# One order of steps for each engine, and cross-attention exponentials that read PSUM head by head, in a two-block decoder

## The chip, the cores and the metric

The kernel runs on one core of a Trainium2 chip. The metric is the device time of one execution in microseconds (us), the median of several runs. The engines are PE (matrix products; PEld is its loading of weights), DVE (vector), ACT (activation functions), POOL (general) and SP (which issues the transfers). Each takes its own instructions in order; they meet at semaphores.

## The reference

The input x is 32 sequences of 128 tokens of width 128, in float32; the context is 32 x 77 x 128. Two decoder blocks follow each other, each of three sublayers, and after each sublayer comes a layer norm of the sum:

```python
x = _layernorm(x + _L0_attn_ref(x, ...))           # causal attention, 16 heads of 8, ALiBi bias
x = _layernorm(x + _L0_xattn_ref(x, ctx, ctx, ...)) # cross-attention over 77 keys
x = _layernorm(x + _L0_ffn_ref(x, ...))            # 8 experts, all computed, the best 2 mixed
x = _layernorm(x + _L1_attn_ref(x, ...))           # linear attention (elu + 1)
x = _layernorm(x + _L1_xattn_ref(ctx, ctx, x, ...)) # 5 sampled places for each head
x = _layernorm(x + _L1_ffn_ref(x, ...))            # a spiking hidden layer, 5 steps
```

The part that the change rewrites is the softmax of the cross-attention:

```python
attn = jnp.einsum('bhqd,bhkd->bhqk', q, k) * SCALE
attn = jax.nn.softmax(attn, axis=-1)
x = jnp.einsum('bhqk,bhkd->bhqd', attn, v)
```

## The kernel before, in words

The 32 sequences are 8 groups of 4. The first block of a group is its x half, the second block its y half. A pipeline of two halves runs them: in the first round the x half of group 0 alone, then seven full rounds in which the x half of group n stands beside the y half of group n - 1, then the y half of the last group alone. A list, ORDER, made by `schedule()`, says in what order the steps of both halves come in a round, and every engine walks the same list (`run`), each doing its own part of a step and skipping steps in which it has none. x steps are named ("a1", i) for the first attention, ("a2", i) for the second, ("m", i) for the experts; y steps have names such as "norm4", ("place", k), ("head", h), ("score", q), ("mix", q), "uT", "y6", and the table says behind which x step each of them stands.

An attention is 16 chunks (4 sequences x 4 groups of 4 heads), spread over 22 steps. In the second attention, in step i: PE computes the scores S(i) of one chunk into PSUM bank i % 2, then transposes the probabilities of chunk i - 4 (PT, line 503) and multiplies those of i - 5 by the values (PV). DVE in step i takes chunk i - 1: a maximum over the keys of each head into mx (L976), a wait on itself, and the subtraction of it from PSUM into the tile Pq (L977), which frees the bank. ACT takes chunk i - 2: one exponential of 4 x 77 columns within Pq (L699), then copies PT(i - 4) to SBUF (L688), and after every fourth chunk the product with the values (pv, L715). POOL prepares masked keys (L841) two steps ahead, once S(i - 4) is written. DVE divides by the sum (L984, L985) and adds the residual.

In the first attention DVE adds a bias into Pq, takes the maximum, and POOL subtracts it (L868). A sublayer ends with a norm: DVE's moments into mv, POOL's inverse deviation (vare, then rs, L831 and L833), DVE's normalization (L955). Both halves use the same tiles mv, vare and rs.

The y half's sampled attention goes by heads. For head h, DVE turns loaded rows into a one-hot matrix (hit, L1268); PE gathers with 60 small matmuls (one step later in the table); DVE weights the result (L1175) into a ring of four, and POOL adds pairs (L894), which frees the ring. After every four heads `score` and later `mix` run on DVE, with one exponential on ACT between them (L773). "c5T", "y5", "norm5", "xT5", "h6", "square", "y6" and ("spikes", k) follow beside the experts; ("tab", b) builds the tables for the next y half (L1042 and after it).

An expert is four products of 128x512 (w_fc), four GELUs on ACT (L750), and 32 matmuls with w_proj; DVE accumulates (L1078).

Of the kernel before, what the change touches and what calls it, by code (L numbers as in the profile page):

```python
# [14 lines left out]
P = 128  # L15
# [5 lines left out]
B = 4  # L21
# [14 lines left out]
CHAIN = (55, 75)  # L36
# [99 lines left out]
def schedule():  # L136

    after = {  # L140
# [6 lines left out]
        ("a2", 7): [("head", 5)], ("a2", 8): [("head", 6), ("mix", 0)], ("a2", 9): [("head", 7)],  # L147
        ("a2", 11): [("head", 8)], ("a2", 12): [("head", 9), ("score", 1)], ("a2", 13): [("head", 10)],
        ("a2", 14): [("mix", 1)], ("a2", 15): [("head", 11)], ("a2", 16): [("head", 12)],
        ("a2", 18): [("head", 13), ("score", 2)], ("a2", 19): [("mix", 2)], ("a2", 20): [("head", 14)],  # L150
        ("a2", LAST): [("head", 15)],
        "xT2": [("head", 16)], ("m", 0): [("score", 3)], ("m", 1): [("mix", 3)], ("m", 3): ["c5T"],
        ("m", 4): ["y5", "norm5"], ("m", 5): ["norm5b"], ("m", 6): ["xT5"], ("m", 7): ["h6"],
        ("m", 8): ["square", "y6", ("spikes", 0), ("spikes", 1)], ("m", 9): [("spikes", 2)],
        ("m", 10): [("spikes", 3)], ("m", 12): [("spikes", 4)], ("m", 13): ["out"],
    }
    beside = {
        "gates": ["gate_exp", "gate_shares"], ("m", 1): [("tab", 0)], ("m", 6): [("tab", 1)], ("m", 7): [("tab", 2)],
        ("m", 11): [("tab", 3)],
    }  # L160
    steps = ["load", "xT0", "prep1"] + [("a1", i) for i in range(NATT)]
    steps += ["kv2", "xT1", "prep2"] + [("a2", i) for i in range(NATT)]
    steps += ["xT2", "gates"] + [("m", i) for i in range(2 * NE + 2)] + ["end"]
    order = []
    for x in steps:
        order += [("x", x)] + [("x", b) for b in beside.get(x, [])] + [("y", y) for y in after.get(x, [])]
    return order


ORDER = schedule()  # L170


def decoder(nc, a, out):
    NB = a["x"].shape[0]
    G = NB // B
    with ExitStack() as ctx:  # L176
# [41 lines left out]
        def run(eng, first, second):  # L218

            def both(gx, gy):  # L220
                for half, step in ORDER:
# [49 lines left out]
        masked = sb("masked", [P, NB])  # L271
# [35 lines left out]
        mv = sb("mv", [P, B, 2])  # L307
        pause = sb("pause", [P, 1])
        vare = sb("vare", [P, B])
        rs = sb("rs", [P, B])  # L310
# [27 lines left out]

        e4, t4, k4 = area(0, [2, T]), area(2 * T, [2, T]), area(4 * T, [B, D])
# [23 lines left out]
        max_ready = signal("row_maxima_ready", NCHUNK)  # L363
        shifted = signal("scores_shifted", NCHUNK)
        probs = signal("probabilities_ready", 2 * NCHUNK)
# [34 lines left out]
        def _(sp):  # L400
# [52 lines left out]
            run(sp, first, second)  # L453
# [3 lines left out]
        def _(pe):  # L457
# [25 lines left out]
            def attention(g, s, i):  # L483
# [198 lines left out]
            run(pe, first, second)  # L682

        @block.scalar
        def _(act):
# [4 lines left out]
            def attention(g, s, i):  # L690
                nk = (P, NKEY)[s - 1]
                if 2 <= i < NCHUNK + 2:

                    k = i - 2
                    if s == 1:
                        act.wait_ge(shifted.sem, shifted.at(g, k + 1))
                    else:
                        act.wait_ge(em(("S", s, k)), product_read(g, ("S", s, k)))
                    act.activation(Pq[:, k % 4, :, 0:nk], Pq[:, k % 4, :, 0:nk], ACT.Exp).then_inc(probs.sem, 1)  # L699
# [83 lines left out]
            run(act, first, second)  # L783

        @block.gpsimd
        def _(pool):
# [42 lines left out]
            def inverse_deviation(g, var, done, n):  # L829
# [15 lines left out]
            def first(g, step):  # L845
# [15 lines left out]
                elif step[0] in ("a1", "a2"):  # L861
# [13 lines left out]
                    if i == LAST:  # L875
                        inverse_deviation(g, var_ready, rs_ready, s)
                elif step == "end":
                    inverse_deviation(g, var_ready, rs_ready, 3)

            def second(g, step):  # L880
                if step in ("norm4b", "norm5b", "out"):
                    inverse_deviation(g, var2_ready, rs2_ready, {"norm4b": 1, "norm5b": 2, "out": 3}[step])
# [16 lines left out]
            run(pool, first, second)  # L899

        @block.vector
        def _(dve):
# [38 lines left out]
            def moments(g, src, done, n):  # L941
# [5 lines left out]
                for b in range(B):  # L947
                    m = dve.bn_aggr(mv[:, b, :], stats[:, b, :])  # L948
                m.then_inc(done.sem, 1)

            def normalize(g, src, dst, ready, scaled, n):

                dve.wait_ge(scaled.sem, scaled.at(g, 2 * n))
                for b in range(B):
# [4 lines left out]
            def attention(g, s, i):  # L959
                nk = (P, NKEY)[s - 1]  # L960
                if 1 <= i < NCHUNK + 1:
# [4 lines left out]
                    if k >= 4:  # L966
                        dve.wait_ge(wr(("PT", s, k - 4)), product_done(g, ("PT", s, k - 4)))
# [323 lines left out]
            run(dve, first, second)  # L1291
# [73 lines left out]
```

## Time and profile before

| what | value |
|---|---|
| median of 3 runs | 1969.22 us (1968.28 to 1971.03) |
| profiled execution | 1952.85 us |
| its span, first to last instruction | 1951.0 us |
| mean granted TensorE clock | 0.898 of full |
| PE, PEld, DVE busy | 1589.1, 1231.8, 1406.8 us |
| ACT, POOL busy | 668.6, 641.3 us |
| HBM read, written | 64.73 MB, 2.75 MB |

The busy times are sums over the span; a share under 100% on all engines says that each waits at times for another, and where it waits is read from the stretches and the waits below. The profiled execution is shorter than the median of the runs by 0.8%.

### The profile page before, as it was taken

Reading aid. Unit: us, or ns where it says so; the run is one execution under the profiler, and the core shown is the slowest. Engines: PE = TensorE matmul, PEld = TensorE weight load, DVE = VectorE, ACT = ScalarE, POOL = GpSimd, SP = SyncE. Lnnn points to the kernel's source line nnn. Section 1 sums busy time; section 2 is a strip of 40 time slices with the busy share of each in tenths; the row PEclk is TensorE's granted clock in tenths of the full one; section 3 lists DMA queues with packets and bytes.
Section 4 is the critical chain, followed back from the end, with each engine's and each line's share of the span. In section 5 each row is a group of like instructions: output and inputs, shape, how many; then the busy total and the mean of one; then the engine's idle time right before and its main releaser. Section 6 shows DMA issues by size and latency. Waiting matters only on the chain. (4 is left out here: it accounts for less than half of the span.)

```text
span 1951.0 us, 38505 instructions
## 1 busy us (share of the span) xinstructions
PE 1589.1 (81%) x15488; PEld 1231.8 (63%) x15488; DVE 1406.8 (72%) x3223; ACT 668.6 (34%) x1367; POOL 641.3 (33%) x914
## 2 busy tenths in 40 slices
PE   6779877997879979798798987899787987879353
PEld 4656667666666657676585666766576765767242
DVE  4534878678786778767786687867878677876585
ACT  4433422434233433334333343243423343333100
POOL 7301633034420544106431164304442063410031
PEclk9889978999789978899898998899878997989756
DMA  6000021000310012000220002100031001200040
GB/s 201 1 1 1 1 79 61 1 15 1 96 44 1 15 34 88 18 1 15 61 78 1 15 1 88 52 1 15 15 90 35 1 15 36 86 18 7 0 138 6
DMA packets 27558, 69.94 MB, mean 36 GB/s; under 512 B 3160, under 2 KB 14456, under 8 KB 27000
## 3 DMA queue, kind: packets, MB, share of 16 engines
q1 hardware_dynamic: 27384, 67.49, 11.3%
q8 instruction: 125, 2.05, 0.4%
q14 instruction: 49, 0.40, 0.1%
HBM read 64.73 MB, written 2.75 MB: 35 GB/s over the span
## 5 line engine op out<-in xcount | busy, mean ns | idle before, releaser
L459 PE MATMUL ps<-KM,qT 128*128 128x308 f32 (+1 forms) x512 | 244.0, 569 | 64.3 <-DVE Pq L977 37.2
L459 PE MATMUL ps<-pt,VM 96*128 96x128 f32 (+1 forms) x2048 | 290.5, 290 | 4.1 <-issue 4.1
L459 PEld LDWEIGHTS ps<-pt,VM 96*128 96x128 f32 (+1 forms) x2048 | 268.2, 205 | 7.6 <-issue 5.5
L894 POOL TENSOR_TENSOR scratch<-scratch 128x160 f32<-128x160 f32 x256 | 144.5, 578 | 383.0 <-DVE scratch L1175 382.2
L831 POOL TENSOR_TENSOR vare<-mv,power 128x4 f32<-128x4 f32 x48 | 9.7, 202 | 775.8 <-DVE mv L948 775.8
L459 PE MATMUL ps<-xT,w_fc 128*128 128x512 f32 x512 | 241.9, 611 | 25.2 <-ACT hT L750 25.2
L459 PEld LDWEIGHTS ps<-w_proj,hT 128*128 128x128 f32 x2048 | 235.9, 192 | 16.3 <-issue 16.3
L699 ACT ACTIVATE Pq<-Pq 128x512 f32<-128x512 f32 (+1 forms) x256 | 140.1, 547 | 304.3 <-POOL Pq L868 159.5
L459 PEld LDWEIGHTS ps<-tab,hit 80*128 80x128 bf16 x7680 | 215.0, 98 | 39.8 <-DVE hit L1268 22.5
L459 PE MATMUL ps<-tab,hit 80*128 80x32 bf16 x7680 | 216.6, 180 | 27.6 <-DVE hit L1268 20.3
L459 PE MATMUL ps<-w_proj,hT 128*128 128x128 f32 x2048 | 237.8, 275 | 0.0
L841 POOL TENSOR_TENSOR KM<-kT,early 128x512 f32<-128x512 f32 (+1 forms) x256 | 227.3, 897 | 16.8 <-PE ps L459 10.6
L750 ACT ACTIVATE hT<-ps 128x512 f32<-128x512 f32 x256 | 151.3, 597 | 233.2 <-PE ps L459 233.0
L503 PEld LDWEIGHTS ps<-early,Pq 128*77 128x77 f32 (+1 forms) x1024 | 128.6, 150 | 138.7 <-ACT Pq L699 70.7
L688 ACT COPY pt<-ps 128x512 f32<-128x512 f32 (+1 forms) x256 | 148.4, 580 | 187.2 <-PE ps L503 185.5
L503 PE MATMUL ps<-early,Pq 128*77 128x128 f32 (+1 forms) x1024 | 165.2, 286 | 53.9 <-ACT pt L688 39.3
L868 POOL TENSOR_TENSOR Pq<-Pq,mx 128x512 f32<-128x512 f32 x128 | 139.4, 1089 | 116.9 <-DVE mx L973 116.8
L459 PEld LDWEIGHTS ps<-xT,w_fc 128*128 128x128 f32 x512 | 86.9, 194 | 141.4 <-ACT hT L750 100.9
L459 PEld LDWEIGHTS ps<-KM,qT 128*128 128x128 f32 x512 | 86.7, 206 | 107.2 <-issue 65.3
L1175 DVE TENSOR_TENSOR scratch<-ps,w 128x320 f32<-128x320 f32 x256 | 117.1, 482 | 44.9 <-PE ps L459 44.6
L1078 DVE SCALAR_TENSOR_TENSOR xb<-ps,gw,xb 128x128 f32<-128x128 f32 x224 | 63.0, 344 | 95.0 <-PE ps L459 94.8
L1268 DVE TENSOR_SCALAR hit<-hit,keys 80x2560 bf16<-80x2560 bf16 x128 | 121.5, 949 | 9.0 <-DMA hit<-u_rows 8.9
(158 smaller groups left out, 2156.4 us busy)
## 6 DMA issues: line engine op xcount, KB each, us to landing
hit<-u_rows SPq DMA_DIRECT2D x128, 400.0 KB, 3.5
xin<-in_x_dram SPq DMA_DIRECT2D x8, 256.0 KB, 3.0
w_fc<-in_L_ffn_fc_w_dram SPq DMA_DIRECT2D x1, 2048.0 KB, 17.6
out_dram<-xs SPq DMA_DIRECT2D x16, 128.0 KB, 1.8
late<-in_late_dram SPq DMA_DIRECT2D x1, 1453.0 KB, 11.1
ctxin<-in_ctx_dram SPq DMA_DIRECT2D x8, 154.0 KB
hT<-in_mask_BxS_if_dram SPq DMA_DIRECT2D x1, 1232.0 KB, 13.0
bias<-in_c_bias_dram SPq DMA_DIRECT2D x1, 1024.0 KB, 8.0
```

Source lines behind the costliest of these rows:

```text
L459: return pe.matmul(o, lhsT, rhs, start=start, stop=stop)
L503: m = pe.transpose(ap(("PT", s, k))[0:nk, n * P:(n + 1) * P], Pq[:, k % 4, n, 0:nk], ident[:, :])
L688: act.copy(dst, ap(name) if src is None else src).then_inc(em(name), 1)
L699: act.activation(Pq[:, k % 4, :, 0:nk], Pq[:, k % 4, :, 0:nk], ACT.Exp).then_inc(probs.sem, 1)
L750: act.activation(hT[:, e % 2, c, :], ap(name), ACT.Gelu).then_inc(em(name), 1)
L831: pool.tensor_tensor(vare[:, :], mv[:, :, 1], power[:, 1, :], ALU.add).then_inc(done.sem, 1)
L841: pool.tensor_tensor(KM[:, i % 4, :, 0:nk], spread_rows(kT[:, b * nk:(b + 1) * nk], HC), headmask[:, c * HC:(c + 1) * HC].unsqueeze(2).bro ...
L868: pool.tensor_tensor(Pq[:, k % 4, :, :], Pq[:, k % 4, :, :], mx[:, k % 4, :].unsqueeze(2).broadcast_to([P, HC, P]), ALU.subtract)\
L894: pool.tensor_tensor(kvs[:, h % HH, 2 * p:2 * p + 2, :, :].rearrange("q b n e -> q (b n) e"), gwt[:, k % 4, :, :, 0, :].rearrange("q b n e ...
L1078: m = dve.scalar_tensor_tensor(out=ys[:, b, :], in0=ap(name)[:, b * P:(b + 1) * P], scalar=gw[:, b, e:e + 1], in1=(ys if e else xs)[:, b, ...
L1175: dve.tensor_tensor(gwt[:, k % 4, :, :, :, :].rearrange("q t n s e -> q t (n s) e"), src, bc(w, 2 * E), ALU.mult).then_inc(em(name), 1)
L1268: dve.tensor_scalar(rows, rows, keyrow[0:NR, 0:1], None, ALU.is_equal)\
```

## The change

The one table becomes five, one for each engine (`BEHIND`), and `order_of(engine)` builds the list that this engine walks. The x steps keep their order on every engine; a y step or a ("tab", b) can now stand behind different x steps on different engines. Most y steps move by one to three x steps. Among the moves on DVE: norm4 from behind a1 step 8 to behind 10 with norm4b behind 11; place(1) from 15 to 16, place(2) from 16 to 18 beside place(3); mix(1) from a2 step 14 to 16; mix(2) from a2 step 19 to behind step 2 of the experts, together with head 16, score(3) and mix(3); the first table from step 1 to step 6 of the experts. PE's head 15 goes from behind the last a2 step to behind step 20, its head 16 from behind xT2 to behind the gates. ACT's mix(3) goes from expert step 1 to 2. POOL's head 1 stands behind a2 step 7, heads 2 to 6 behind step 8.

In the second attention DVE now makes the negated maximum alone. ACT reads the scores from PSUM, one exponential for each of the four heads with the column of mx as its bias, and frees the bank. max_ready counts both attentions; probs only the first. The halves get mv, vare and rs of their own, and masked moves into the scratch area.

```diff
-ORDER = schedule()
+def order_of(engine):
+    steps, beside = schedule()
+    after = BEHIND[engine]
     order = []
     for x in steps:
-        order += [("x", x)] + [("x", b) for b in beside.get(x, [])] + [("y", y) for y in after.get(x, [])]
+        for own in [x] + beside.get(x, []):
+            order.append(("x", own))
+            order += [("x" if step[0] == "tab" else "y", step) for step in after.get(own, [])]
     return order
...
+    "act": {
+        "prep1": ["xT3", "kv4"], ("a1", 12): ["xT4", "q5"], ("a1", 21): ["uT"], ("a2", 9): [("mix", 0)],
+        ("a2", 14): [("mix", 1)], ("a2", 19): [("mix", 2)], ("m", 2): [("mix", 3)], ("m", 6): ["c5T"], ("m", 9): [
+           "xT5", "h6"],
+    },
+    "pool": {
+        ("a1", 0): ["xT3"], ("a1", 10): ["norm4b"], ("a1", 14): ["xT4"], ("a2", 7): [("head", 1)], ("a2", 8): [
+           ("head", 2), ("head", 3), ("head", 4), ("head", 5), ("head", 6)], ("a2", 11): [("head", 7)], ("a2", 12): [
+           ("head", 8)], ("a2", 14): [("head", 9)], ("a2", 15): [("head", 10), ("head", 11)], ("a2", 18): [
+           ("head", 12)], ("a2", 19): [("head", 13), ("head", 14)], ("a2", 21): [("head", 15), ("head", 16)],
+        ("m", 4): ["norm5b"], ("m", 10): ["out"],
+    },
+    "dve": {
+        "load": ["xT3"], ("a1", 2): ["elu"], ("a1", 3): ["kvmask"], ("a1", 5): [("ratio", 0)], ("a1", 8): [
+           ("ratio", 1)], ("a1", 10): ["norm4"], ("a1", 11): ["norm4b"], ("a1", 14): ["scale5", ("place", 0)],
+        ("a1", 16): [("place", 1)], ("a1", 18): [("place", 2), ("place", 3)], "kv2": [("head", 0)], ("a2", 2): [
+           ("head", 1)], ("a2", 3): [("head", 2)], ("a2", 5): [("head", 3)], ("a2", 6): [("head", 4), ("head", 5)],
+        ("a2", 7): [("score", 0), ("head", 6)], ("a2", 9): [("head", 7)], ("a2", 10): [("mix", 0)], ("a2", 11): [
+           ("head", 8), ("head", 9)], ("a2", 12): [("score", 1), ("head", 10)], ("a2", 13): [("head", 11)],
+        ("a2", 14): [("head", 12)], ("a2", 16): [("mix", 1)], ("a2", 17): [("score", 2), ("head", 13)], ("a2", 19): [
+           ("head", 14)], ("a2", 21): [("head", 15)], ("m", 2): [("mix", 2), ("head", 16), ("score", 3), ("mix", 3)],
+        ("m", 6): [("tab", 0)], ("m", 7): ["norm5", ("tab", 1)], ("m", 8): ["norm5b", "square"], ("m", 9): [
+           ("tab", 2)], ("m", 10): [("spikes", 0), ("spikes", 1)], ("m", 11): [("spikes", 2)], ("m", 12): [
+           ("spikes", 3), ("spikes", 4)], ("m", 13): ["out", ("tab", 3)],
+    },
...
@@ def attention on PE
-                    pe.wait_ge(probs.sem, probs.at(g, (s - 1) * NCHUNK + k + 1))
+                    if s == 1:
+                        pe.wait_ge(probs.sem, probs.at(g, k + 1))
+                    else:
+                        pe.wait_ge(em(("S", s, k)), product_read(g, ("S", s, k)))
...
@@ def attention on ACT
                     else:
-                        act.wait_ge(em(("S", s, k)), product_read(g, ("S", s, k)))
-                    act.activation(Pq[:, k % 4, :, 0:nk], Pq[:, k % 4, :, 0:nk], ACT.Exp).then_inc(probs.sem, 1)
+                        name = ("S", s, k)
+                        if k >= 4:
+                            act.wait_ge(wr(("PT", s, k - 4)), product_done(g, ("PT", s, k - 4)))
+                        act.wait_ge(max_ready.sem, max_ready.at(g, NCHUNK + k + 1))
+                        for n in range(HC):
+                            m = act.activation(Pq[:, k % 4, n, 0:nk], ap(name)[:, n * nk:(n + 1) * nk], ACT.Exp,
+                                               bias=mx[:, k % 4, n:n + 1])
+                        m.then_inc(em(name), 1)
...
@@ def attention on DVE
                     else:
-                        link(g, dve.tensor_reduce(mx[:, k % 4, :], src, AX, ALU.max))
-                        dve.tensor_tensor(Pq[:, k % 4, :, 0:nk], src, bc(mx[:, k % 4, :], nk), ALU.subtract)\
-                           .then_inc(em(name), 1)
+                        dve.tensor_reduce(mx[:, k % 4, :], src, AX, ALU.max, negate=True)\
+                           .then_inc(max_ready.sem, 1)
```

## Rows read from the trace of the kernel before

**Rows 1.** The page, part 1: busy us (share of the span) xinstructions, by engine.

```profile
PE 1589.1 (81%) x15488; PEld 1231.8 (63%) x15488; DVE 1406.8 (72%) x3223; ACT 668.6 (34%) x1367; POOL 641.3 (33%) x914
```

**Rows 2.** Busy us by stretch: length, PE, PEld, DVE, ACT, POOL; clock, DMA, GB/s.

```profile
1114.00:1190.70 76.70, 59.26 (x334) 43.11 (x332) 62.09 (x121) 33.38 (x71) 47.39 (x58) 0.92 0.09 23
1190.70:1267.10 76.40, 64.20 (x1205) 58.46 (x1206) 64.88 (x140) 22.94 (x56) 29.16 (x51) 0.88 0.21 67
1267.10:1342.60 75.50, 71.41 (x399) 50.10 (x399) 48.97 (x142) 27.41 (x45) 2.43 (x4) 0.99 0.03 10
...
1809.00:1951.00 142.00, 60.16 (x1088) 49.00 (x1088) 90.87 (x205) 11.29 (x23) 28.98 (x41) 0.59 0.17 50
```

**Rows 3.** Groups by line and shape: busy us, mean ns | idle before, releaser.

```profile
L977 DVE TENSOR_TENSOR Pq<-ps,mx 128x308 f32<-128x308 f32 x128 | 61.4, 480 | 4.4
...
L688 ACT COPY yo<-ps 128x128 f32<-128x128 f32 x48 | 12.4, 258 | 33.1 <-PE ps L459 32.3
...
L761 ACT ACTIVATE scratch<-ps 128x256 f32<-128x256 f32 x32 | 10.6, 388 | 1.6 <-PE ps L459 1.6
...
L768 ACT ACTIVATE qT<-ps,late 128x512 f32<-128x512 f32 x8 | 5.5, 687 | 2.3 <-PE ps L459 2.2
...
L739 ACT ACTIVATE qT<-ps 128x512 f32<-128x512 f32 x8 | 4.8, 597 | 16.5 <-PE ps L459 16.5
```

**Rows 4.** Timeline, full round, first two experts: start us, us, engine line op.

```profile
1276.38 1.09 ACT L750 ACTIVATE hT<-ps 128x512 f32<-128x512 f32 x2
...
1277.03 1.99 PE L459 MATMUL ps<-xT,w_fc 128*128 128x512 f32 x4 [1.60 <-ACT hT L750]
...
1278.85 3.73 PE L459 MATMUL ps<-w_proj,hT 128*128 128x128 f32 x32
```

**Rows 5.** Timeline, x-only round, second attention, steps 7 and 8.

```profile
84.61 0.30 PEld L459 LDWEIGHTS ps<-KM,qT 128*128 128x128 f32 x2
...
84.98 0.62 PEld L503 LDWEIGHTS ps<-early,Pq 128*77 128x77 f32 x4
...
85.87 0.58 ACT L688 COPY pt<-ps 77x512 f32<-77x512 f32 x1 [0.90 <-PE ps L503]
...
86.46 0.30 PEld L459 LDWEIGHTS ps<-KM,qT 128*128 128x128 f32 x2
...
88.62 1.08 ACT L715 COPY pv<-ps 64x128 f32<-64x128 f32 x4 [0.31 <-PE ps L459]
```

**Rows 6.** Timeline, full round, end of the second attention.

```profile
1252.11 0.23 DVE L1193 TENSOR_REDUCE scratch<-scratch 128x16 f32<-128x80 f32 x1 [0.34 <-ACT scratch L773]
...
1253.80 1.46 DVE L1200 TENSOR_REDUCE o<-scratch 128x32 f32<-128x160 f32 x4
...
1256.27 0.29 DVE L985 TENSOR_TENSOR oT<-pv,rden 128x128 f32<-128x128 f32 x1
...
1256.62 0.49 PE L459 MATMUL ps<-late,oT 128*128 128x128 f32 x2 [2.79 <-DVE oT L985]
```

**Rows 7.** Busy time from S(4) to S(15), second attention, full and x-only.

```profile
1199.89:1238.27 38.38, 33.68 (x577) 30.55 (x574) 34.17 (x68) 13.65 (x34) 17.73 (x31) 0.96 0.28 90
79.04:101.17 22.13, 21.35 (x150) 18.25 (x150) 13.77 (x29) 13.31 (x32) 7.42 (x13) 0.98 0.00 1
```

**Rows 8.** Timeline, full round, weight loads of step 7 with a head.

```profile
1207.78 0.30 PEld L459 LDWEIGHTS ps<-KM,qT 128*128 128x128 f32 x2
...
1209.63 1.66 PEld L459 LDWEIGHTS ps<-tab,hit 80*128 80x128 bf16 x60
...
1211.23 0.30 PEld L459 LDWEIGHTS ps<-KM,qT 128*128 128x128 f32 x2
```

**Rows 9.** Waits, second attention of the full round: us in total, times, longest.

```profile
PE ps L459 <- DVE Pq L977: 4.7, 4, 1.7
```

**Rows 10.** Timeline of DVE, first attention of the full round.

```profile
1149.48 1.83 DVE L955 TENSOR_SCALAR xs<-xb,mv,rs 128x128 f32<-128x128 f32 x4 [2.41 <-POOL rs L833]
...
1180.74 0.95 DVE L984 RECIPROCAL rden<-pv 128x128 f32<-128x128 f32 x1 [2.10 <-ACT pv L715]
```

More of the change, by code:

```diff
@@ L35 @@
 START = (0, 0)
-CHAIN = (55, 75)
+CHAIN = (39, 75)
 PACKS = {
@@ L136, in schedule @@
 def schedule():
-    after = {
[6 rows of a table removed]
[L147 to L156, printed above, removed]
     beside = {
-        "gates": ["gate_exp", "gate_shares"], ("m", 1): [("tab", 0)], ("m", 6): [("tab", 1)], ("m", 7): [("tab", 2)],
-        ("m", 11): [("tab", 3)],
+        "gates": ["gate_exp", "gate_shares"],
     }
@@ new lines @@
+BEHIND = {
+    "sp": {
+        "load": ["xT3"], ("a1", 7): ["uT"], ("a1", 8): [("head", 0)], ("a1", 14): [("head", 1)], ("a1", 15): [
+           ("head", 2)], "xT1": [("head", 3)], ("a2", 4): [("head", 4)], ("a2", 6): [("head", 5)], ("a2", 17): [
+           ("head", 6), ("head", 7), ("head", 8), ("head", 9), ("head", 10)], ("a2", 19): [("head", 11),
+           ("head", 12)], ("m", 1): [("head", 13), ("head", 14), ("head", 15)], ("m", 11): ["out"],
+    },
[5 rows of a table added]
+           ("head", 9)], ("a2", 12): [("head", 10)], ("a2", 13): [("head", 11)], ("a2", 14): [("head", 12)],
+        ("a2", 16): [("head", 13)], ("a2", 20): [("head", 14), ("head", 15)], "gate_shares": [("head", 16)],
+        ("m", 1): [("tab", 0)], ("m", 6): ["c5T"], ("m", 7): [("tab", 1), "y5"], ("m", 9): ["xT5", ("tab", 2), "h6"],
+        ("m", 10): ["y6"], ("m", 14): [("tab", 3)],
+    },
[10 more added lines that the diff above has]
+        ("m", 4): ["norm5b"], ("m", 10): ["out"],
+    },
+    "dve": {
[3 rows of a table added]
+           ("head", 1)], ("a2", 3): [("head", 2)], ("a2", 5): [("head", 3)], ("a2", 6): [("head", 4), ("head", 5)],
[6 more added lines that the diff above has]
+           ("spikes", 3), ("spikes", 4)], ("m", 13): ["out", ("tab", 3)],
+    },
+}
@@ L173, in decoder @@
+ORDER = order_of("pe")
 def decoder(nc, a, out):
@@ L216, in ap, with run @@
             return ps[:, banks.bank(name), :]
-        def run(eng, first, second):
+        def run(eng, name, first, second):
+            order = order_of(name)
             def both(gx, gy):
-                for half, step in ORDER:
+                for half, step in order:
                     if half == "x" and gx is not None:
@@ L306, in decoder @@
         stats = sb("stats", [P, B, 6])
-        mv = sb("mv", [P, B, 2])
+        mv_of = {half: sb(f"mv_{half}", [P, B, 2]) for half in "xy"}
         pause = sb("pause", [P, 1])
-        vare = sb("vare", [P, B])
-        rs = sb("rs", [P, B])
+        vare_of = {half: sb(f"vare_{half}", [P, B]) for half in "xy"}
+        rs_of = {half: sb(f"rs_{half}", [P, B]) for half in "xy"}
         power = sb("power", [P, 2, B])
@@ L451, in second @@
                         sp.dma_start(group(out, g, P, b, B // 2), xs2[:, b:b + B // 2, :]).then_inc(stored.sem, 16)
-            run(sp, first, second)
+            run(sp, "sp", first, second)
             sp.wait_ge(stored.sem, stored.at((0, G - 1), 32))
@@ L681, in _ @@
             pe.wait_ge(w_loaded, 16 * NLOAD[0])
-            run(pe, first, second)
+            run(pe, "pe", first, second)
         @block.scalar
@@ L782, in _ @@
             act.wait_ge(prepared, 3)
-            run(act, first, second)
+            run(act, "act", first, second)
         @block.gpsimd
@@ L827, in values, with inverse_deviation @@
                 m.then_inc(vm_ready.sem, 1)
-            def inverse_deviation(g, var, done, n):
+            def inverse_deviation(g, half, var, done, n):
+                mv, vare, rs = mv_of[half], vare_of[half], rs_of[half]
                 pool.wait_ge(var.sem, var.at(g, n))
@@ L897, in second @@
                                            ALU.add).then_inc(kvs_ready.sem, 1)
-            run(pool, first, second)
+            run(pool, "pool", first, second)
         @block.vector
@@ L953, in normalize @@
                 dve.wait_ge(scaled.sem, scaled.at(g, 2 * n))
+                mv, rs = mv_of[half_now[0]], rs_of[half_now[0]]
                 for b in range(B):
@@ L1289, in second @@
                     assert links["y"] == CHAIN[1], links
-            run(dve, first, second)
+            run(dve, "dve", first, second)
 def constants():
```

20 lines of the change are left out of this document (12 added, 8 removed), and 11 rows, old and new, of tables (BEHIND, after).

## The prediction

> **What bounds the kernel now.** Read the page first: PE is busy for 81% of the span, DVE for 72%, ACT for 34% [rows 1]. No engine is full, so the question is where PE stands still. The view by stretches answers it (its first three rows are the stages of one full round, the last is the y-only round). One full round (an x half of one group beside a y half of the group before) takes about 228.6 us and there are seven of them; one x-only round comes first, one y-only round last. In the full round the stretch of the first attention is 76.7 long with PE busy 59.3 and DVE 62.1; that of the second is 76.4 with 64.2 and 64.9; the experts take 75.5 with PE busy 71.4 and DVE only 49.0 [rows 2]. So the experts are bound by PE, and in both attentions PE and DVE take turns at being late: PE idles 17.4 + 12.2 + 4.1 = 33.7 us a round. The y-only round is 142.0 long with PE busy 60.2 and DVE 90.9 [rows 2], a chain through DVE. Whatever the change is worth must come out of those 33.7 us, or be lost in the rounds where one half runs alone.
>
> **The subtraction that leaves DVE.** In each of the 16 chunks of the second attention DVE makes a maximum and a subtraction, the latter 480 ns [rows 3]. It goes, with the wait between them: about 0.5 x 16 = 8 us of DVE a group. DVE has no slack in that stretch, so this is real, but only as far as PE waits for it.
>
> **What ACT gets.** One exponential of 128x308 becomes four of 128x77 that read PSUM, each with a column of the tile mx as bias. No such instruction is in the trace. The nearest row is the copy of 128x128 out of PSUM, 258 ns; a column costs (597 - 388) / 256 = 0.82 ns, so 77 columns come to 258 - 42 = 216. A bias read from memory costs 687 - 597 = 90 ns. Four of 306 are 1.22 us [rows 3]. Two activations in a row took 1.09 us where one takes 0.60, so each pair overlaps by 0.1 [rows 3, 4] and the four take 0.92; I take 0.96, a little more because they read and write other tiles than those. Bounds: below, no price for the bias, 4 x 216 - 300 = 0.56 us; above, the form of 256 columns with a bias and no overlap, 4 x (388 + 90) = 1.91 us.
>
> The 90 ns for the bias is what the Trainium skill also states (ScalarE: Activation LUTs, under What ACT_TABLE_LOAD costs): a pointer operand adds 93 ns, an ACTIVATE with such a bias takes 280 ns and 0.833 ns a column, neighbours overlap by 93 ns. By that page the four would take an estimated 1.10 us instead of 0.96, which would make the first round 1.5 us longer and leave the rest as it is.
>
> **The new loop.** The subtraction freed the bank of scores; now the last exponential does. PE in step i issues the scores S(i), then the transposes PT(i-4); ACT in step i does the exponentials of i-2, then the copy of PT(i-4). S(i+1) needs the bank of S(i-1), which ACT frees only behind the copy of PT(i-4), which needs PE's transposes behind S(i). That closes a loop: S(i) to PT 0.37, PT to the start of its copy 0.89, copy 0.58, exponentials 0.96 [rows 5], and 0.06 from another engine's end to PE's start, as from DVE's product at 1256.56 to PE at 1256.62 [rows 6]: 2.86 us a step. Where a group's pv is copied (steps 8 and 12 are those with scores behind them) ACT must also wait for PV: from S(8) at 86.46 to the four copies at 88.62 it is 2.16, and 2.16 + 1.08 + 0.96 + 0.06 = 4.26 us [rows 5].
>
> In the x-only round the 11 steps from S(4) to S(15) take 22.13 us, 2.01 each, with PE busy 21.35 [rows 7]. They will take 9 x 2.86 + 2 x 4.26 = 34.3: **12 us lost**, once. With the bounds of the four exponentials it is 8 to 23.
>
> In a full round a step that also has a head's gather on PE is 3.45 us of PE work, from 1207.78 to 1211.23; S, PT and PV are 1.85 of it and the 60 small matmuls 1.60 [rows 8]. The loop of 2.86 hides under it. What shows: step 10, which has no head, 2.86 - 1.85 = 1.0; steps 8 and 12, 4.26 - 3.45 = 0.8 each: 2.6 us a round. Against it, PE waited 4.7 us for the subtraction in this stretch, all of which goes [rows 9], less what the maximum alone would still cost. Gain so far 2 us a round at best; I take 1.
>
> **The order, second attention.** DVE's mix(2) moves from step 19 to behind step 2 of the experts, with score(3), mix(3) and head 16. mix(2) runs from 1252.11 to 1255.26, 3.15 us, right ahead of the last reciprocal, and PE waits 2.79 us for that reciprocal's product [rows 6]. mix(1) moves later into that tail and head 12 earlier out of it, about as much as each other. From S(15) at 1238.27 [rows 7] to that product's use at 1256.62 it is 18.4 us; DVE's load there falls by 3.15 for the mix and 0.5 for the last subtraction. Worth 3.65 on DVE; PE has one gather more (1.6) to do ahead of the last projection, so 2. Second attention in sum: 3 us a round, between -1 and 6.
>
> **The order, first attention.** norm4b follows norm4 by one step instead of two, and POOL's part stands behind its step 10 directly. The wait of 2.41 us that DVE has there today (POOL is queued behind a later chunk) gets shorter, since POOL comes to it earlier and DVE has one chunk's work ahead of it: gain 1 to 2.4. place(2) and place(3) both come after step 18, so that DVE has work while it now waits 2.10 us for the copy of pv [rows 10]. DVE's sum of work stays. Sum 3.5 if all of it reaches PE; since PE idles elsewhere in that stretch, I take 2, between 0 and 4. The separate mv, vare and rs for each half cost nothing, and nor does SP's order: its queue has no x step in these places. The memory of the sums of the mask goes into scratch before its first use.
>
> **The order, experts.** ACT's mix(3) comes between the GELUs of the first and second expert today: table load, exponential, table load, and PE waits 1.60 us for the GELU behind them [rows 4]. It moves behind those of step m2, where PE has 3.73 us of the first expert's output products to do. Gain 1.6 of PE, the bound here. c5T, y5, xT5 and y6 go one to three steps back; they are waits of ACT and DVE today, not PE's. The block that DVE gets behind m2 (two mixes of 3.15 us, a score, a head's weights) delays the first expert's accumulation by little, since an expert is 75.5 / 8 = 9.4 us and only the bank of expert 0 hangs on it. I take 1 us, between 0 and 2.
>
> **Sum.** Seven rounds x (3 + 2 + 1) = 42 gained, 12 lost in the x-only round, the y-only round as it is (its order of work on DVE is nearly the old one): -30. The profiled execution took 1952.9 us (span 1951.0, 1.9 around it), the median of the runs is 1969.2, 0.8% more. 1952.9 - 30 is 1.5% less; on the median that is **1940 us**.
>
> **Rivals.**
> 1. *As summed*, gains of 3 to 8 us a round, first round +8 to +16: 7 x 8 - 8 = 48 and 7 x 3 - 16 = 5 gained, 1921 to 1964. Chance 0.52. For it: the waits above have named ends. Against it: each is one place, and the next late engine may be close.
> 2. *More*: with DVE relieved in both attentions nearly half of the 33.7 us goes, 12 us a round: 7 x 12 - 12 = 72, 1897. For it: DVE's load falls from 64.9 to about 53 in the second attention [rows 2]. Against it: the chains at each norm stay, and nothing in the change shortens them. Chance 0.13.
> 3. *ACT's exponentials set the pace, slower*. It decides from the point where four of them take 1.55 us (3.45 - 1.90 for the rest of the loop), about 390 ns each. At the upper bound of 1.91 the loop is 3.81, the two pv steps 5.2: against 3.45, 8 x 0.36 + 2 x 1.75 + 1.95 = 8.3 us a round and 23 in the first. With the gains without ACT's price (6 + 2.6 a round): 7 x (8.3 - 8.6) + 23 = +21, 1990. Against it: three times the columns. Chance 0.13.
> 4. *A new wait through POOL, about even or slower*. In POOL's order head 1 stands behind step 7 of the second attention, whose mask waits for S(5), and heads 2 to 6 behind step 8. DVE's weights of head 3 (step 5) and head 4 (step 6) need those sums for their ring of four. If DVE is held 2 to 3 us there and the rounds lose it again, with the moved gains halved: 7 x (3 - 2.5) = 3.5 gained against 12 lost, 8.5 slower, 1978; with half of that wait 1969. For it: POOL takes its queue in order, and PE's steps gate it. Against it: POOL is busy only 29.2 of the 76.4 us [rows 2], and DVE has lost work there. Chance 0.17.
> 5. *Nothing*: the subtraction was hidden and moved waits come back elsewhere. The first round's loss is then met by little: within 0.2%. Chance 0.05.
>
> A thing between these: the granted clock. In the y-only round, with PE busy 42%, it is 0.59; the full attentions show 0.92 and 0.88, the experts 0.99 [rows 2]. In the x-only loop PE would be busy for 21 of 34 us; if the clock falls there, S and PT in the loop lengthen and the first round loses some 4 us more. It is in the range.
>
> **Numbers.** A change of 0.2% (4 us) is about what a measurement of this kernel can tell from none. Range: the lower end lies between cases 1 and 2, 1910; the upper takes in case 4 and stops short of case 3, 1982. The first case alone is 1921 to 1964. Case 4 gives 0.05 to faster, 0.03 to same and 0.09 to slower. So faster 0.52 + 0.13 + 0.05 = 0.70, same 0.05 + 0.03 = 0.08, slower 0.13 + 0.09 = 0.22.
>
> **What the profile after would show.** The exponentials of 128x77 at 280 to 330 ns, four in about 1 us. S(4) to S(15) of the x-only round near 34 us with PE waiting for ACT, not DVE. No wait of PE for a subtraction; the wait for the last reciprocal's product below 1 us. No table load between the first two experts that PE waits for. DVE busy near 1407 - 64 = 1343 us. A full round near 222.6. The prediction is wrong if the exponentials take 400 ns or more, if POOL's sums hold DVE, or if PE's idle time a round stays above 30 us.

## The result and the profile after

The changed kernel takes 1873.1 us (median of 4 runs, 1868.9 to 1879.1) against 1970.1 for the kernel before: a ratio of 0.951, 95% interval 0.948 to 0.954. That is 97 us or 4.9% faster; 30 us had been forecast, and 1910 was the lower end of the range. Of the 97 us the two profiled executions show 76 (1952.85 to 1876.99), since the one of before ran 17 us under its median and that of the changed kernel 4 us over its own. The executions of the kernel before that took about 1970 us show a mean granted clock of 0.886 to 0.892, the profiled one 0.898.

The page of the changed kernel, part 1, to be read against [rows 1]:

```profile
span 1875.2 us, 38855 instructions
## 1 busy us (share of the span) xinstructions
PE 1589.1 (85%) x15488; PEld 1227.0 (65%) x15488; DVE 1352.3 (72%) x3095; ACT 726.9 (39%) x1751; POOL 641.6 (34%) x914
```

PE is busy for exactly as long as before, 1589.1 us. In this pair of executions the whole gain is idle time of PE: 361.9 us before, 286.1 now. DVE gave up 54 us, ACT took on 58.

Busy time by stretch in the changed kernel: the three stages of one full round, S(4) to S(15) of the x-only round, and the y-only round (columns as in [rows 2]):

```profile
1076.02:1149.82 73.80, 60.76 (x334) 43.91 (x332) 61.92 (x121) 33.15 (x72) 47.06 (x58) 0.90 0.10 24
1149.82:1220.47 70.65, 62.31 (x1152) 56.68 (x1153) 53.77 (x115) 30.26 (x104) 28.52 (x48) 0.89 0.24 72
1220.47:1294.48 74.01, 73.14 (x458) 51.69 (x455) 52.93 (x152) 27.50 (x45) 3.44 (x6) 0.98 0.04 10
79.76:116.90 37.14, 26.76 (x150) 21.94 (x151) 8.17 (x16) 18.47 (x65) 6.96 (x13) 0.86 0.00 0
...
1733.50:1875.20 141.70, 61.27 (x1088) 50.17 (x1088) 90.01 (x203) 11.23 (x23) 29.05 (x40) 0.58 0.18 50
```

The full round is 218.5 us where that of [rows 2] is 228.6; before, four of the six full rounds whose start and end the landmarks give took 232 to 233, and the means of the six are 231.1 and 218.2: 13 us a round. The second attention fell by 5.8 us in this pair, the first by 2.9, the experts by 1.5. The y-only round did not move (142.0 to 141.7). In the x-only round the stretch of [rows 7] grew from 22.13 to 37.14.

The loop through ACT can be read from the timeline of the x-only round (start us, us, engine, line); the step that begins with the first of these rows lies where the clock was low:

```profile
83.61 0.50 PEld L495 LDWEIGHTS ps<-KM,qT 128*128 128x128 f32 x2 [1.98 <-issue]
...
87.45 0.30 PEld L495 LDWEIGHTS ps<-KM,qT 128*128 128x128 f32 x2 [0.37 <-issue]
...
88.71 0.58 ACT L727 COPY pt<-ps 77x512 f32<-77x512 f32 x1 [1.37 <-PE ps L542]
89.19 0.96 ACT L743 ACTIVATE Pq<-ps,mx 128x77 f32<-128x77 f32 x4
...
90.27 0.30 PEld L495 LDWEIGHTS ps<-KM,qT 128*128 128x128 f32 x2 [0.89 <-issue]
```

From S to S it is 2.82 us (87.45 to 90.27), and 3.84 (83.61 to 87.45) where PE's loads took 0.50 instead of 0.30. The 11 steps of the stretch are six of 2.82, three of 3.84 and the two with a copy of pv, 4.34 each.

Groups by line and shape of the changed kernel, the exponentials and the scores:

```profile
L743 ACT ACTIVATE Pq<-ps,mx 128x77 f32<-128x77 f32 x512 | 123.8, 325 | 31.2 <-DVE mx L1026 30.2
...
L495 PE MATMUL ps<-KM,qT 128*128 128x308 f32 x256 | 109.4, 525 | 31.7 <-ACT Pq L743 25.3 <-ACT qT L785 5.5
```

And the waits over the whole span: first the kernel before, then the changed one (us in total, times, longest):

```profile
PE ps L464 <- DVE xs L955: 48.6, 19, 5.1
...
PE ps L459 <- DVE oT L985: 42.7, 23, 2.8
...
PE ps L459 <- DVE Pq L977: 37.2, 33, 1.8
...
PE ps L459 <- ACT hT L750: 25.2, 15, 2.1
...
PE ps L646 <- DVE scratch L1162: 12.7, 1, 12.7
```

```profile
PE ps L500 <- DVE xs L1003: 73.0, 26, 5.1
...
DVE scratch L1224 <- PE ps L495: 34.1, 58, 1.8
...
PE ps L685 <- DVE scratch L1211: 31.2, 8, 12.4
...
DVE scratch L1224 <- POOL scratch L941: 27.1, 14, 2.6
...
PE ps L495 <- ACT Pq L743: 25.3, 34, 2.3
...
PE ps L495 <- DVE oT L1034: 15.0, 16, 2.5
...
PE ps L495 <- ACT hT L796: 0.8, 1, 0.8
```

The wait for DVE's subtraction is gone, the wait for the divided output fell by two thirds, the wait for the GELU behind the table switch vanished. New are PE's wait for the exponentials (11.7 of the 25.3 us in the x-only round) and DVE's wait for POOL's sums. Two other waits of PE grew: the one for the normalized rows (xs) from 48.6 to 73.0, and the one for DVE's last place step ahead of uT from 12.7 to 31.2, now in every round that has it and 2.7 us in each full one. So a part of what the orders took away came back elsewhere, and the gain is what is left.

### The profile page after: what moved, and what is told of

Same layout as the page of the kernel before. It is cut to its first block and busy times, and to the rows that moved or that the text cites. A ratio compares the mean times of both kernels' runs of the same rounds, so it can differ in the third digit from the quotient of the medians.

```text
span 1875.2 us, 38855 instructions
## 1 busy us (share of the span) xinstructions
PE 1589.1 (85%) x15488; PEld 1227.0 (65%) x15488; DVE 1352.3 (72%) x3095; ACT 726.9 (39%) x1751; POOL 641.6 (34%) x914
## 5 line engine op out<-in xcount | busy, mean ns | idle before, releaser
L495 PE MATMUL ps<-pt,VM 96*128 96x128 f32 (+1 forms) x2048 | 277.0, 281 | 3.6 <-issue 3.6
L495 PE MATMUL ps<-KM,qT 128*128 128x308 f32 (+1 forms) x512 | 248.3, 579 | 35.3 <-ACT Pq L743 25.3
L495 PEld LDWEIGHTS ps<-pt,VM 96*128 96x128 f32 (+1 forms) x2048 | 255.5, 196 | 7.1 <-issue 6.9
L941 POOL TENSOR_TENSOR scratch<-scratch 128x160 f32<-128x160 f32 x256 | 152.9, 618 | 285.4 <-DVE scratch L1224 284.5
L495 PEld LDWEIGHTS ps<-w_proj,hT 128*128 128x128 f32 x2048 | 236.4, 192 | 16.9 <-issue 12.9
L542 PE MATMUL ps<-early,Pq 128*77 128x128 f32 (+1 forms) x1024 | 160.6, 281 | 24.5 <-ACT pt L727 13.5
L915 POOL TENSOR_TENSOR Pq<-Pq,mx 128x512 f32<-128x512 f32 x128 | 135.1, 1056 | 73.5 <-DVE mx L1023 73.3
L878 POOL TENSOR_TENSOR vare_y<-mv_y,power 128x4 f32<-128x4 f32 x24 | 4.9, 203 | 440.7 <-DVE mv_y L995 440.7
L743 ACT ACTIVATE Pq<-ps,mx 128x77 f32<-128x77 f32 x512 | 123.8, 325 | 31.2 <-DVE mx L1026 30.2
L1317 DVE TENSOR_SCALAR hit<-hit,keys 80x2560 bf16<-80x2560 bf16 x128 | 128.1, 1000 | 8.4 <-DMA hit<-u_rows 8.3
```

Source lines behind the costliest of these rows:

```text
L495: return pe.matmul(o, lhsT, rhs, start=start, stop=stop)
L542: m = pe.transpose(ap(("PT", s, k))[0:nk, n * P:(n + 1) * P], Pq[:, k % 4, n, 0:nk], ident[:, :])
L743: m = act.activation(Pq[:, k % 4, n, 0:nk], ap(name)[:, n * nk:(n + 1) * nk], ACT.Exp, bias=mx[:, k % 4, n:n + 1])
L878: pool.tensor_tensor(vare[:, :], mv[:, :, 1], power[:, 1, :], ALU.add).then_inc(done.sem, 1)
L915: pool.tensor_tensor(Pq[:, k % 4, :, :], Pq[:, k % 4, :, :], mx[:, k % 4, :].unsqueeze(2).broadcast_to([P, HC, P]), ALU.subtract)\
L941: pool.tensor_tensor(kvs[:, h % HH, 2 * p:2 * p + 2, :, :].rearrange("q b n e -> q (b n) e"), gwt[:, k % 4, :, :, 0, :].rearrange("q b n e ...
```

## The experiments

The runs share one reading: the time of each stage in the full rounds, taken from ACT's copy of kT, ACT's copy of the scaled qT of the second attention, and DVE's copy of the gates, as means over the full rounds; and the second attention of the x-only round. "Ratio" is to the kernel before, with its 95% interval. The stage times are those of the one profiled execution of each kernel; for the kernel before that is the one 17 us under the median, so differences to it are too small by up to 2.5 us a round, and the medians tell the whole.

| kernel | median us | ratio | x-only, 2nd att. | 1st att. | 2nd att. | experts |
|---|---|---|---|---|---|---|
| before | 1970 | 1 | 50.2 | 77.9 | 78.0 | 75.5 |
| changed | 1873.1 | 0.951 (0.948-0.954) | 66.1 | 73.5 | 70.7 | 74.0 |
| e1 new softmax, old orders | 1982.5 | 1.0075 (1.005-1.010) | 66.8 | 77.2 | 79.7 | 75.5 |
| e2 old softmax, new orders | 1860.5 | 0.945 (0.942-0.948) | 51.0 | 73.5 | 70.5 | 74.3 |
| e3 transposes first | 1857.0 | 0.944 (0.941-0.946) | 57.2 | 72.8 | 70.0 | 74.3 |
| e4 alone round as before | 1856.7 | 0.943 (0.941-0.946) | 50.5 | 73.4 | 70.4 | 74.2 |
| e5 first part back | 1902.0 | 0.965 (0.964-0.967) | 67.0 | 77.9 | 70.4 | 73.9 |
| e6 heads back | 1947.6 | 0.989 (0.985-0.993) | 67.9 | 72.8 | 79.8 | 75.6 |
| e7 experts back | 1936.7 | 0.982 (0.980-0.985) | 67.5 | 73.0 | 70.8 | 83.4 |
| e8 one order | 2042.7 | 1.037 (1.035-1.039) | 68.2 | 73.0 | 84.7 | 83.5 |
| e9 PE's heads late | 1946.2 | 0.989 (0.986-0.992) | 66.1 | 72.3 | 82.1 | 73.9 |
| e10 tail back | 1911.7 | 0.970 (0.967-0.974) | 67.4 | 72.8 | 74.1 | 75.6 |
| e11 place back | 1896.9 | 0.963 (0.961-0.965) | 67.0 | 76.6 | 70.3 | 73.8 |
| e12 both fixes | 1853.6 | 0.941 (0.940-0.943) | 50.5 | 73.1 | 70.0 | 74.3 |
| e13 before, PE early | 2029.4 | 1.030 (1.028-1.032) | 50.3 | 79.4 | 87.3 | 75.5 |
| e14 before, tail moved | 1935.0 | 0.982 (0.981-0.984) | 51.0 | 78.3 | 76.9 | 73.9 |
| e15 before, both | 2005.1 | 1.018 (1.016-1.019) | 50.2 | 78.7 | 85.5 | 74.7 |
| e16 old softmax, transposes first | 1845.3 | 0.937 (0.935-0.938) | 50.1 | 72.1 | 70.5 | 73.8 |

**Softmax or orders.** Two kernels with one half of the change each. e1 takes all five lists back to the one old list:

```diff
+OLD = {("a1", 1): ["xT3"], ("a1", 2): ["kv4"], ...}   # the table of the kernel before
+for engine in BEHIND: BEHIND[engine] = the steps of OLD in which the engine has a part
```

> The changed softmax with the one old order on every engine. Theory A (the orders carry the gain, the softmax mainly pays for its loop through ACT): the x-only round loses 15.8 us as in the changed kernel and the full rounds gain at most 2 us each, so a ratio to the kernel before between 1.000 and 1.008. Theory B (relief of DVE carries it): full rounds 8 us or more shorter, ratio 0.98 or less. Theory C (only the two together): ratio 1.00 to 1.01, and the orders alone also near 1.00.

e2 takes back the lines of the softmax on DVE, ACT and PE:

```diff
-                        dve.tensor_reduce(mx[:, k % 4, :], src, AX, ALU.max, negate=True)\
-                           .then_inc(max_ready.sem, 1)
+                        link(g, dve.tensor_reduce(mx[:, k % 4, :], src, AX, ALU.max))
+                        dve.tensor_tensor(Pq[:, k % 4, :, 0:nk], src, bc(mx[:, k % 4, :], nk), ALU.subtract)\
+                           .then_inc(em(name), 1)
...
-                        for n in range(HC):
-                            m = act.activation(Pq[:, k % 4, n, 0:nk], ap(name)[:, n * nk:(n + 1) * nk], ACT.Exp,
-                                               bias=mx[:, k % 4, n:n + 1])
+                    act.activation(Pq[:, k % 4, :, 0:nk], Pq[:, k % 4, :, 0:nk], ACT.Exp).then_inc(probs.sem, 1)
```

> The new orders with the old subtraction on DVE. Theory A: full rounds 9 to 12 us shorter, no loss in the x-only round, ratio to the kernel before 0.955 to 0.965. Theory B: 0.985 or more. Theory C: 0.99 to 1.00, since DVE still has its 8 us a round and its moved blocks now make PE wait.

Theory A holds, and more than expected: the orders alone gain 5.5%, the softmax alone loses 0.75%. In the changed kernel the softmax costs about 13 us (1873.1 against 1860.5). "The orders" here take in the separate mv, vare and rs of the two halves, which no run has alone. One round of e2 by stretches:

```profile
1061.30:1135.30 74.00, 60.82 (x335) 43.81 (x333) 61.96 (x122) 33.11 (x71) 47.07 (x58) 0.90 0.09 24
1135.30:1205.60 70.30, 62.44 (x1153) 56.48 (x1154) 59.70 (x131) 22.76 (x56) 27.95 (x48) 0.89 0.24 72
1205.60:1279.80 74.20, 73.33 (x457) 51.78 (x454) 52.85 (x152) 27.49 (x44) 3.45 (x6) 0.98 0.04 10
```

DVE is busy for 59.7 us of the second attention instead of 53.8, and the stage is no longer for it. The subtraction still runs, yet PE's waits for it in e2 come to 0.2 us, all in the x-only round. So it was not the subtraction itself that PE waited for before, but a DVE that came to it late. In e1 the subtraction is gone and PE waits in its place for ACT, 51.7 us (41.2 of them in the full rounds) where it had waited 37.2 for DVE; and DVE waits 100.3 us for PE's gathers where it had waited 44.6, so that the time it was given went into that wait:

```profile
DVE scratch L1283 <- PE ps L554: 100.3, 128, 4.7
...
PE ps L554 <- ACT Pq L802: 51.7, 51, 2.3
```

**The loop through ACT.** e3 lets PE issue the transposes PT(i-4) ahead of the scores S(i) in the second attention:

```diff
+                late = s == 2
+                if i < NCHUNK and not late:
+                    scores()
                 if 4 <= i < NCHUNK + 4:
...
                     m.then_inc(wr(("PT", s, k)), 1)
+                if i < NCHUNK and late:
+                    scores()
```

> Changed kernel, but in the second attention PE issues the transposes PT(i-4) ahead of the scores S(i), which cuts the loop S, PT, copy, exponentials. If the loop is what costs the x-only round 15.8 us: that round is some 13 us shorter and the full rounds up to 2.6 us each, 0.98 to 0.99 of the changed kernel. If ACT's own work (0.96 + 0.58 us a step) sets the pace, or the bank of the transposes, nothing moves.

The second attention of the x-only round falls from 66.1 to 57.2 us. In its timeline PE comes back to the scores after 1.85 us, as before the change:

```profile
85.52 0.30 PEld L495 LDWEIGHTS ps<-KM,qT 128*128 128x128 f32 x2
85.89 1.12 PEld L495 LDWEIGHTS ps<-pt,VM 96*128 96x128 f32 x8
86.93 0.48 PEld L546 LDWEIGHTS ps<-early,Pq 128*77 128x77 f32 x4
87.37 0.30 PEld L495 LDWEIGHTS ps<-KM,qT 128*128 128x128 f32 x2
...
91.28 0.30 PEld L495 LDWEIGHTS ps<-KM,qT 128*128 128x128 f32 x2 [2.02 <-POOL KM L894]
```

That is 8.9 of the 15.9 us, where some 13 had been expected: the order of transposes and scores closes the loop and makes the larger part of the loss. What stays is in three steps of 3.9 us: two like the one from 87.37 to 91.28, in which ACT's four exponentials stand behind its 1.07 us of copies of pv, and one where the clock was low (93.59 to 97.49). Full rounds gain 1.6 us each on average (218.2 to 216.6), within what was expected. e4 keeps the subtraction in the round where the x half is alone:

```diff
+                    elif g is START:
+                        dve.tensor_reduce(mx[:, k % 4, :], src, AX, ALU.max).then_inc(max_ready.sem, 1)
+                        dve.wait_ge(max_ready.sem, max_ready.at(g, NCHUNK + k + 1))
+                        dve.tensor_tensor(Pq[:, k % 4, :, 0:nk], src, bc(mx[:, k % 4, :], nk), ALU.subtract)\
+                           .then_inc(em(name), 1)
```

> Changed kernel, but the round in which the x half is alone keeps the subtraction on DVE and one exponential a chunk. If the loss of the x-only round is the new softmax alone: 15 to 16 us less than the changed kernel (0.9915), full rounds unchanged at 218.4 us. If the loss came from the orders, no difference.

It saves 15.6 us in that stage and 16.4 in all: the loss of the x-only round is the new softmax. e12 joins both edits:

> Changed kernel with the round in which the x half is alone as before, and with PE's transposes ahead of the scores in the second attention of all other rounds. If the two gains add (15 us in the first round, 1.9 us in each of seven rounds): 1873 - 15 - 13 = 1845, faster than the changed kernel and than either fix alone (1857). If they overlap: 1855.

1853.6, nearer to "overlap": the transposes' gain in the full rounds came out smaller beside it, 0.6 us a round against e4 (rounds of 214 to 220 us, not steady).

**Which stretch.** e5, e6 and e7 put the y steps of one stretch back to their old places on PE, ACT, POOL and DVE, with `BEHIND[engine]` merged from the old table for those steps.

> Changed kernel, but the y steps beside the first attention (xT3 to uT) stand where they stood before, on PE, ACT, POOL and DVE alike. If the gains of the three stretches are independent (77.2 to 73.5 us here): 3.7 us in each of seven rounds, 26 us slower than the changed kernel, 1899. If the stretches share one bottleneck: less than 8 us, or far more.

> Changed kernel, but the heads, scores and mixes stand where they stood before. Independent gains: the second attention's 79.7 to 70.7 us come back, 9 us a round and perhaps 1 to 2 more in the experts (the table switch for mix(3)): 63 to 75 us slower, 1936 to 1948. If it is DVE's order in the first attention that matters more: under 30 us.

> Changed kernel, but the y steps beside the experts (c5T to out) and the tables stand where they stood before. Independent gains: 75.5 to 74.0 us, 10 us slower at most, 1883. If DVE's block behind step 2 makes the earlier c5T wait: more, 20 to 40 us, because PE waits for o5 in step 3.

e5 and e6 came as from independent stages: the first attention returns to 77.9, the second to 79.8 with 1.6 in the experts, and the two losses, 29 and 75 us, together make 104 of the 110 us that the orders gain (1970.1 to 1860.5). e7 shows what the moved tail needs: with mix(3) behind step 2, the old c5T behind step 3 makes PE wait 6.9 us a round for o5, and the stage grows to 83.4.

```profile
PE ps L758 <- DVE o L1308: 6.9, 1, 6.9
```

**One list or five.** e8 gives all engines one list with DVE's places.

```diff
+    for step in CANON:                    # the y steps in the order of their data
+        found = place["dve"].get(step, place["pe"].get(step, place["act"].get(step)))
+        low = max(low, found, xs.index("prep1"))
+        at[step] = low
...
+    for engine in BEHIND: BEHIND[engine] = one
```

> Changed kernel, but all engines walk one list, in which each y step stands where DVE has it in the changed kernel (PE's or ACT's place where DVE has no part; a step never ahead of the one it needs). Theory D (it is DVE's placement that counts): within 10 us of 1873. Theory E (that each engine has an order of its own counts, since the head steps of PE run one to two x steps ahead of DVE's): PE waits for heads, 30 us or more slower than the changed kernel.

2042.7 us, slower than the kernel before, but not in every stage. The first attention stays at 73.0: its gain needs the new places, not lists that differ. The second attention goes to 84.7 and the experts to 83.5. In the experts, by the timeline of one round, this is ACT's part of mix(2), which in the one list stands behind step 2 with mix(3): between the two ACT waits 7.2 us for DVE's score(3), the GELUs stand behind it, and PE waits for them.

```profile
1347.36 0.27 ACT L849 ACTIVATE scratch<-scratch 128x80 f32<-128x80 f32 x1 [7.17 <-DVE scratch L1267]
...
1349.59 3.78 PE L525 MATMUL ps<-xT,w_fc 128*128 128x512 f32 x4 [4.74 <-ACT hT L826]
```

In the changed kernel's lists PE has eight of the heads 1 to 15 one step ahead of DVE (head 8 two), six in the same step and head 14 one step behind. Behind a step named ("head", h), PE gathers and DVE weights the same head, h - 1. e9 takes this difference away and nothing else:

```diff
+for h, i in {1: 2, 2: 3, 3: 5, 4: 6, 5: 6, 6: 7, 7: 9, 8: 11, 9: 11, 10: 12, 11: 13, 12: 14, 13: 17, 14: 19, 15: 21}.items():
+    moved("pe", ("head", h), ("a2", i))
```

> Changed kernel, but PE's heads 1 to 15 stand behind the same steps of the second attention as DVE's (one to two steps later than now); nothing else moves. Theory E (PE a head ahead of DVE is what keeps DVE and PE from waiting for each other): the second attention grows by most of 9 us a round, 40 to 65 us slower than the changed kernel. Theory F (what counts is only how many gathers lie ahead of S(15) and DVE's load in the tail): under 15 us.

The second attention goes from 70.7 to 82.1 us, more than its whole gain, and the kernel is 73 us slower, where theory E had 40 to 65. The waits of e9 say how (whole span):

```profile
DVE scratch L1235 <- PE ps L506: 121.4, 111, 5.8
...
PE ps L506 <- ACT Pq L754: 37.1, 39, 2.2
PE ps L506 <- DVE oT L1045: 29.2, 16, 2.8
```

DVE waits 121 us for gathers instead of 34, comes late to its maxima and to its reciprocals, and PE waits for both.

**The tail and the places.** e10 puts mix(2), head 14, head 16, score(3) and mix(3) back, and e11 the three place steps.

```diff
+moved("dve", ("mix", 2), ("a2", 19))
+moved("dve", ("head", 14), ("a2", 20))
+moved("dve", ("head", 16), "xT2")
+moved("pe", ("head", 16), "xT2")
+moved("dve", ("score", 3), ("m", 0))
+moved("dve", ("mix", 3), ("m", 1))
+moved("act", ("mix", 3), ("m", 1))
```

> Changed kernel, but mix(2), head 14, head 16, score(3) and mix(3) stand where they stood before on DVE, head 16 also on PE and mix(3) on ACT. The prediction gave this 2 us in the second attention and 1 in the experts, 21 us over seven rounds. Theory F: 4 to 6 us a round, 30 to 40 us. Theory E: 21 us or less.

```diff
+moved("dve", ("place", 1), ("a1", 15))
+moved("dve", ("place", 2), ("a1", 16))
+moved("dve", ("place", 3), ("a1", 18))
```

> Changed kernel, but place(1), place(2) and place(3) stand behind steps 15, 16 and 18 again on DVE. The first attention gained 4.4 us a round. If DVE's block between the last two maxima was what made PE wait for ACT's exponentials there: 2.5 to 4.4 us a round, 18 to 31 us. If it was the wait of norm4b for POOL: under 7 us.

The tail is worth 3.4 us in the second attention and 1.6 in the experts, 38 us in all. The place steps are worth 3.1 of the 4.4 us of the first attention, 24 us in all; where the other 1.3 come from was not tried alone. In a round of the changed kernel PE waits little for the exponentials that feed that stage's transposes; before, this was the longest of PE's entries. Over the whole span it is 70.7 us before, 24.9 in the changed kernel and 52.2 in e11 (PEld in the first attention of one round, before and after):

```profile
PEld ps L503 <- ACT Pq L699: 9.0, 6, 3.7
```

```profile
PEld ps L542 <- ACT Pq L736: 2.9, 2, 1.7
```

**From the other side.** e13 to e15 start from the orders and the softmax of the kernel before; e14 and e15 also keep the changed kernel's steps beside the experts.

```diff
+for h, i in {1: 1, 2: 1, 3: 2, 4: 3, 5: 5, 6: 7, 7: 8, 8: 9, 9: 11, 10: 12, 11: 13, 12: 15, 13: 16, 14: 18, 15: 20}.items():
+    moved("pe", ("head", h), ("a2", i))                               # e13, e15
+for step in ("mix", 2), ("head", 16), ("score", 3), ("mix", 3):       # e14, e15
+    moved("dve", step, ("m", 2))
+moved("pe", ("head", 16), "gate_shares")
+moved("act", ("mix", 3), ("m", 2))
```

> Orders and softmax of the kernel before, but PE's head h stands behind the step at which DVE has head h - 1. Theory E alone (the lead of PE over DVE makes the second attention's 9 us): 40 to 60 us faster than the kernel before. Theory G (the lead is worth something only with DVE's blocks moved out of the tail; before, DVE waited for gathers only 6 us a round): 0 to 15 us faster, or slower, since PE then waits for the hits instead.

> Softmax, first part and heads of the kernel before, but mix(2), head 16, score(3), mix(3) behind step 2 of the experts, and the steps beside the experts as in the changed kernel. By the change undone from the other side (5 us a round): 35 us faster than the kernel before. If it is worth only what PE waited for the last reciprocal (2.8 us) and the table switch (1.6 us): 31 us at most; by the prediction 21.

> The two edits before together. If the lead and the emptied tail add up to the changed kernel's second attention: 9 + 1.6 us a round, some 70 us faster than the kernel before, near 1900 (the first attention's 4.4 us a round is still missing). Theory G's rival, that DVE's own placing of heads, score(0), score(1) and the first two mixes counts as well: 1915 to 1935.

The tail, with the steps beside the experts, gives 35 us from this side, the tail alone 38 from the other. The lead of PE alone costs 59 us: against DVE's old places PE reaches each gather before its hit is made.

```profile
PE ps L565 <- DVE hit L1376: 103.6, 48, 5.7
```

e15 has both and takes 2005.1 us: slower than the kernel before by 35, where a gain of 35 to 70 had been expected, and slower than e14 by 70. So a lead that was worth 11 us a round beside DVE's new places, which make the hits of two heads in steps 6 and 11, is a loss beside the old ones. The two leads are not the same list: e13 and e15 put fourteen of the fifteen heads ahead, the changed kernel eight. Which of DVE's single moves is needed was not tried; the 4 us a round of the second attention that the tail does not explain are those of both lists together.

**The fastest.** e16 is e2 with PE's transposes first.

> New orders, the subtraction on DVE in all rounds, PE's transposes ahead of the scores in the second attention. If the order of those two only mends the loop through ACT: no difference to the same kernel without it (1860.5). If it also brings ACT's copy forward: 5 to 13 us faster, which would make it the fastest, 1848 to 1855.

1845.3 us, 0.937 of the kernel before, faster than every other kernel here, and 15 us faster than e2, where 13 at most had been expected: the subtraction stays on DVE. Why the earlier transposes help even where no loop runs through ACT's four exponentials is not shown; the stage means moved by 1.4 us in the first attention and 0.5 in the experts, which the edit does not touch, and by nothing in the second attention.

## Why the prediction was wrong

The direction was right, the size was a third of what was measured, and the time fell below the range. Between the two profiled executions the stages add up: 7 x 13 = 91 us gained in the full rounds and 15.4 lost in the x-only round make 76, where 42 and 12 had been forecast; the other 21 us of the 97 are the distances of the two profiled executions from their medians.

- **The loop through ACT: right.** Four exponentials take 0.96 us where 0.96 was taken, the loop 2.82 where 2.86 was, a pv step 4.34 (93.09 to 97.43) where 4.26 was. By the page ScalarE: Activation LUTs of the Trainium skill (What ACT_TABLE_LOAD costs), 280 ns and 0.833 a column would have been an estimated 344 ns each and an overlap of 93 ns; the trace has 325, and four in 0.96 us are an overlap of 113 ns.
- **The x-only round: 15.4 us lost where 12 were forecast.** The term was short by the low clock, which made three steps 1.0 us longer each and which the prediction had named as 4 us outside the sum.
- **"The subtraction that leaves DVE ... this is real, but only as far as PE waits for it", 1 us a round: wrong in kind.** e1 gained about 0.5 us a round from it (16.6 us lost in the x-only round, 12.9 in the medians), and e2 lost the wait without it. The rows of the waits name the instruction that came last, not what made it late.
- **"The order, second attention", 3 us a round with the line above: this step failed.** It measured 7.3 against the mean of the rounds before. It priced the tail at 2, which is 3.4 (e10), and put the moves of the heads at nothing: the only thing it took from PE's own places was "one gather more (1.6) to do ahead of the last projection", not the slack that they give between two engines. Those moves are the other 3.9 us, and with PE's heads put at DVE's steps alone (e9) 11.4 us a round are lost.
- **"The order, first attention", 2 us within 0 to 4: 4.4.** The place steps, priced at the 2.10 us of one DVE wait, are worth 3.1: they no longer stand ahead of the last maxima of the stage, on which POOL, ACT and so PE's transposes hang, and with them back (e11) PE's wait for the exponentials goes from 24.9 to 52.2 us.
- **"The order, experts", 1 us: 1.5.** PE's wait for the GELU fell from 25.2 to 0.8 us, as forecast.
- **The round that stood for all.** [rows 2] show one of 228.6 us; most took 232. That hid 2 to 3 us a round that were there to be gained.
- **DVE's wait for POOL, rival 4, came**: 27.1 us in all, and 3.9 in the round shown. In those steps S followed S after 3.44 us, PE's own work, so DVE had the time. It is seen beside the gain, not tried alone.
- **Rival 2, "more", was the nearest case**, with 1897 us and a chance of 0.13. Its argument, DVE's load, was not the cause; e2 has the load and the gain.

## What to carry to other kernels

When two engines hand work to each other within one step of a common list, look at which of them uses the other's product in that same step; letting the producer run a step ahead for half of the heads was worth 11 us a round, and taking nearly 8 us of work a round off DVE nothing clear. The lists have to fit each other: moving only one engine's list cost 3.0% here, and one list for all ended 3.7% behind the kernel before. And before work is moved to a less busy engine, follow what then stands behind it in that engine's queue: here a buffer was freed behind a copy that waited for its own user.

## What the runs showed of the hardware

In the x-only round the granted clock stood at 0.86 over S(4) to S(15), with PE busy 26.8 of 37.1 us, against 0.98 with PE busy 21.35 of 22.13 before [rows 7]. It did not fall in that stretch at first: in both kernels it is at its lower level, 1.2 GHz, from 69.8 us on, and comes back at 80.0 before (PE busy 8.5 of those 10.2 us) and at 86.8 in the changed kernel (12.7 of 17.0). Two of the three steps of 3.84 us lie there, with the two weight loads of the scores in 0.50 us, not 0.30; the third lies where it is low again, from 97.1 to 100.5.

PE's busy time for the same 15488 products goes with the mean clock: 1570 us in e16 (0.908), 1589 before and after (0.898 and 0.897), 1626 in e13 and e9 (0.869 and 0.873), 1662 in e8 (0.863). Of the 163 us by which e8 is longer than the changed kernel, 73 are longer products and 90 idle time of PE. Idle time alone does not set the clock: the kernels before and after have the same mean, with 362 and 286 us of it.
